# Value bias of the second 8-headed attention added where its transposed heads leave PSUM

## The diff under test

`FOLDED` keeps only the first attention. For the second (`"3a"`, the transposed heads), `T_hi` becomes two activations that add the bias column as they leave PSUM, and `T_lo` two VectorE instructions that add it and subtract the high part. The fold of layer 3, its copy and its own row are gone; `add_row` there waits for the broadcast rows. `WARMED` goes from 7000 to 9500. All five lists are new (here cut to the SP list, the end of VectorE's and a part of GpSimd's).

```diff
 EPS = 1e-5
 MASKED = -1e30
 ALL_MASKED, LEAST = 1e27, 1e-30
-FIRST_ROWS = 2
+FIRST_ROWS = 1
 STEEP, BELOW = 1e28, -5e27
 GREATEST = 3e38
...
 SHIFT = {"0": "ln1_b", "0m": "ln2_b"}
 EARLY = ("k0", "q0")
 DIRECT = {(0, "0")}
-FOLDED = {"o0": 0, "o3": 3}
+FOLDED = {"o0": 0}
+UNFOLDED = ("3a",)
 
 COLUMNS = (("ln1_g", "L0_gnn_ln1_g", C), ("ln1_b", "L0_gnn_ln1_b", C), ("ln2_g", "L0_gnn_ln2_g", C), ("ln2_b", "L0_gnn_ln2_b", C),
...
 STEP = {name: step for steps in STEPS.values() for name, step in steps.items()}
 
 STEP_IN = {("T_full", "0"): (905, 1000), ("T_full", "0m"): (905, 1000), ("T_full", "0a"): (722, 825), ("T_full", "3a"): (722, 825),
-           ("T_hi", "0"): (524, 630), ("T_hi", "0m"): (524, 630), ("T_hi", "0a"): (524, 630), ("T_hi", "3a"): (524, 630), ("T_hi", 3): (524, 630),
+           ("T_hi", "0"): (524, 630), ("T_hi", "0m"): (524, 630), ("T_hi", "3a"): (905, 1000), ("T_lo", "3a"): (760, 840), ("T_hi", 3): (524, 630),
            ("qk_out", 4): (490, 600), 
            ("p_inv", 1): (190, 250), ("p_inv", 2): (190, 250),
...
 WARM = 1500
 SHORT_GAP = 450
 FILLER = 430
-WARMED, FILLER_WARM = 7000, 260
+WARMED, FILLER_WARM = 9500, 260
...
 ORDER = {
     "SP":
-        "load.0.0 load.0.0.1 w_load.1.0 load_cols.0.0 w_load.0.0 load.1.0 load_adj.0.0 load.2.0 w_load.2.0 load_rows.0.0 w_load.3.0 "
-        "w_load.4.0 load_adj.2.0 load.3.0 load_adj.1.0 w_load.4.2 w_load.4.3 w_load.4.1 load_rows.1.0 w_load.5.2 w_load.5.1 w_load.5.3 "
-        "load_adj.3.0 w_load.5.0 w_load.9.0 w_load.6.0 w_load.8.0 w_load.7.0 w_load.11.0 w_load.10.0 w_load.12.0 w_load.13.0 w_load.15.0 "
-        "w_load.14.0 w_load.16.0 w_load.16.0.1 w_load.17.0 w_load.17.0.1 store.1.4 store.2.4 store.0.4 store.3.4 store.3.4.1",
+        "load.0.0 load.0.0.1 load_adj.0.0 w_load.1.0 load_cols.0.0 w_load.0.0 load.2.0 load.1.0 w_load.2.0 w_load.3.0 load.3.0 load_rows.0.0 "
+        "load_adj.1.0 w_load.4.1 load_adj.2.0 load_adj.3.0 w_load.4.0 w_load.4.2 w_load.4.3 w_load.5.1 w_load.5.3 w_load.5.0 w_load.5.2 "
+        "w_load.7.0 w_load.8.0 w_load.9.0 w_load.6.0 load_rows.1.0 w_load.10.0 w_load.11.0 w_load.12.0 w_load.13.0 w_load.15.0 w_load.14.0 "
+        "w_load.17.0.1 w_load.17.0 w_load.16.0.1 w_load.16.0 store.0.4 store.2.4 store.1.4 store.3.4.1 store.3.4",
     "PE":
...
     "DVE":
...
-        "o_add.3.4 o_add.3.4.1 stats.3.4 stats.3.4.1 centre.3.4 centre.3.4.1 rescale.3.4 rescale.3.4.1",
...
+        "centre.0.4 centre.2.4.1 rescale.0.4.1 centre.2.4 p_inv.3.4 rescale.0.4 rescale.2.4 o_add.3.4 rescale.2.4.1 o_add.3.4.1 stats.3.4 "
+        "stats.3.4.1 rescale.1.4 centre.3.4.1 centre.3.4 rescale.3.4.1 rescale.3.4",
     "POOL":
...
-        "w_lo_pool.4.0 T_rest.0.0m norm.1.0 add_row.1.0 w_lo_pool.5.3 w_lo_pool.5.0 w_lo_pool.5.1 v_low.2.0 w_lo_pool.5.2 h_lo.0.0 rstd.1.mid "
-        "h_lo.0.0.1 w_lo_pool.6.0 h_lo.0.0.2 h_lo.0.0.3 w_lo_pool.7.0 norm.2.0 T_rest.1.0m add_row.1.mid w_lo_pool.8.0 rstd.2.mid add_row.3.0 "
-        "h_lo.1.0 v_low.3.0 h_lo.1.0.1 T_rest.2.0m h_lo.1.0.2 w_lo_pool.9.0 h_lo.1.0.3 w_lo_pool.11.0 add_row.2.mid h_lo.2.0 norm.3.0 "
...
+        "add_row.0.0 add_row.1.0 norm.0.0 T_rest.3.0 w_lo_pool.4.1 w_lo_pool.4.0 v_low.1.0 rstd.0.mid w_lo_pool.4.3 w_lo_pool.4.2 norm.1.0 "
+        "T_rest.0.0m v_low.2.0 w_lo_pool.5.1 w_lo_pool.5.3 w_lo_pool.5.2 rstd.1.mid w_lo_pool.5.0 h_lo.0.0 h_lo.0.0.1 h_lo.0.0.2 add_row.2.0 "
+        "T_rest.1.0m h_lo.0.0.3 norm.2.0 add_row.0.mid w_lo_pool.6.0 w_lo_pool.8.0 w_lo_pool.7.0 rstd.2.mid h_lo.1.0 h_lo.1.0.1 w_lo_pool.9.0 "
...
             full = op("T_full", s, l, 0, t, ("load_cols", 0, 0, 0) if l in SHIFT else None)
             hi = op("T_hi", s, l, 0, full)
             return hi, op("T_rest", s, l, 0, hi)
-        hi = op("T_hi", s, l, 0, t)
+        hi = op("T_hi", s, l, 0, t, ("load_cols", 0, 0, 0) if l in UNFOLDED else None)
         full = op("T_full", s, l, 0, t) if l == 4 else None
         return hi, op("T_lo", s, l, 0, hi, full)
 
...
         x = [op("y_add", s, 0, 0, *(("y2", s, 0, i) for i in range(N_TILES)), row)]
         x = one_head(s, 2, one_head(s, 1, x))
         t = split(s, 3, *x)
-        row = op("add_row", s, 3, 0, ("T", s, 3, 0), ("fold_out", 0, 3, 0))
+        row = op("add_row", s, 3, 0, ("T", s, 3, 0), ("load_rows", 1, 0, 0))
         o = attention(s, 3, t)
         x = normalised(s, 3, op("o_add", s, 3, 0, o, row))
         x = one_head(s, 4, x)
...
                         pool.wait_ge(*xn_ready.last(("apply", s, l, g) for g in graphs(s, l)))
                     else:
                         pool.wait_ge(*filled.at(("T", s, l, 0)))
-                    if l in ("0", 3):
+                    if l == "0":
                         pool.wait_ge(*emptied(("fold", 0, int(l), 0)))
                     elif first_of["add_row", l] == op:
                         pool.wait_ge(rows_in[1].sem, 16)
...
                     for c in range(C):
                         mm(flat(op, D), cols[f"bv{l}"][:, c:c + 1].broadcast_to([P, P]), staged(j, 0)[:, c, :], start=c == 0, stop=False)
 
-                    last = mm(flat(op, D), ident[0:1, 0:1].broadcast_to([1, P]), own_rows[0:1, 1 if l else 0, :], start=False, stop=True)
+                    last = mm(flat(op, D), ident[0:1, 0:1].broadcast_to([1, P]), own_rows[0:1, 0, :], start=False, stop=True)
                 elif name == "T":
                     src = xn[s] if l in ("0", "0a", "0m", "3a") else x[s]
                     if l in ("0", "0m"):
...
                     elif l in FULL:
                         act.wait_ge(*emptied(u))
                         activation(xT[s][:, 0], full(s), ACT.Copy).then_inc(hi_taken.sem, 1)
+                    elif l in UNFOLDED:
+                        read(u)
+                        for c in range(C):
+                            last = activation(xT[s][:, 0, c], halves(u)[:, c], ACT.Identity, bias=cols[f"bv{l[0]}"][:, c:c + 1])
+                        last.then_inc(hi_taken.sem, 1)
                     else:
                         read(u)
                         activation(xT[s][:, 0], halves(u), ACT.Copy).then_inc(hi_taken.sem, 1)
...
                 elif name == "T_lo":
                     u = ("T", s, l, 0)
                     dve.wait_ge(*hi_taken.at(("T_hi", s, l, 0)))
+                    if l in UNFOLDED:
+                        dve.wait_ge(cols_in.sem, 16)
+                        for c in range(C):
+                            last = V.scalar_tensor_tensor(out=xT[s][:, 1, c], in0=halves(u)[:, c], scalar=cols[f"bv{l[0]}"][:, c:c + 1],
+                                                          in1=xT[s][:, 0, c].bitcast(F32), op0=ALU.add, op1=ALU.subtract)
+                        taken_by(u, last)
+                        continue
                     low(u, ("T_full" if l == 4 else "T_hi", s, l, 0), xT[s][:, 1], xT[s][:, 0].bitcast(F32))
                 elif name == "v_rest":
                     low(("v", s, l, 0), ("v_hi", s, l, 0), rest(s), v_part(s, l, 0), by_feature)
```

## The computation

```python
def _L2_gnn_ref(x, adj, Wq, bq, Wk, bk, Wv, bv, Wo, bo, gamma, beta):
    q = (x @ Wq + bq).reshape(b, n, H, HD)
    k = (x @ Wk + bk).reshape(b, n, H, HD)
    v = (x @ Wv + bv).reshape(b, n, H, HD)
    scores = jnp.einsum('bhnd,bhmd->bhnm', q, k) * scale
    scores = jnp.where(mask, jnp.float32(-jnp.inf), scores)
    attn = jax.nn.softmax(scores, axis=-1)
    h = jnp.einsum('bhnm,bmhd->bnhd', attn, v).reshape(b, n, d)
    h = h @ Wo + bo
    y = h + x
    return (y - mu) * jax.lax.rsqrt(var + EPS) * gamma + beta

x = _L0_gnn_ref(x, adj, adj, ...)
x = _L1_gnn_ref(x, adj, ...)
x = _L2_gnn_ref(x, adj, ...)
x = _L3_gnn_ref(x, adj, ...)
```

## Baseline

| | |
|---|---|
| time, median of 3 runs | 229.78 us (229.47 to 229.81) |
| the profiled execution | 230.39 us |
| its span, slowest of 8 cores | 228.4 us (cores: 226.6 to 228.4) |
| PE, matmuls | 217.5 us busy, 95% |
| DVE, VectorE | 181.3 us, 79% |
| ACT, ScalarE | 172.1 us, 75% |
| POOL, GpSimd | 125.7 us, 55% |
| granted TensorE clock, mean of the cores | 0.991 to 0.998 |

### Profiler output for the unedited kernel

The page is one execution under the profiler, slowest core; times in us unless marked ns, Lnnn a source line. Parts: engine busy times, 40 slices in busy tenths (PEclk is TensorE's granted clock), DMA queues, the critical chain, the costliest instruction groups (busy, mean ns, idle before and its releaser), DMA issues.

```text
span 228.4 us, 5901 instructions; the slowest of 8 cores (226.6 to 228.4 us)
## 1 busy us (share of the span) xinstructions
PE 217.5 (95%) x2048; PEld 206.6 (90%) x2048; DVE 181.3 (79%) x700; ACT 172.1 (75%) x438; POOL 125.7 (55%) x123
## 2 busy tenths in 40 slices
PE   7899999999999899999999999999999989999990
PEld 6798999899999899999999999899899879998980
DVE  2669899997787542882495579999999999989995
ACT  2558999999999889468668855997896998454630
POOL 2237767889784767525338811471625163768712
PEclk9999999999999999999999999999999999999997
DMA  4761842402121002010000500010000000000014
GB/s 116 230 139 50 180 146 82 123 10 68 49 70 46 3 9 87 0 50 0 0 3 0 114 26 3 3 46 3 0 3 1 3 1 3 1 3 0 0 49 138
DMA packets 10686, 10.61 MB, mean 46 GB/s; under 512 B 801, under 2 KB 10529, under 8 KB 10530
## 3 DMA queue, kind: packets, MB, share of 16 engines
q1 hardware_dynamic: 10658, 10.24, 16.5%
HBM read 9.19 MB, written 1.05 MB: 45 GB/s over the span
## 4 chain that ended last, share of the span: by engine, by line
PE 43%; ACT 28%; DVE 20%; issue 5%; DMA 2%; POOL 1%; DVEq 0%; SPq 0%; POOLq 0%
PE bank L842 20%; ACT e L1104 9%; PE bank L991 8%; PE bank L1021 4%; ACT p L1109 3%; PE bank L932 3%; DVE p L1168 2%; DVE stats L1211 2%; DVE bank L1172 2%; PE bank L892 2%; DVE xn L1266 2%; PE bank L1007 2%; ACT w_w L1057 2%; DVE xn L1237 2%; DVE xT L1168 2%
## 5 line engine op out<-in xcount | busy, mean ns | idle before, releaser
L1172 DVE CUSTOM_DVE_ANT_0 bank<-bank,bias 128x128 f32<-128x128 f32 x152 | 39.0, 320 | 13.4 <-PE bank L1007 11.6
L1104 ACT ACTIVATE e<-bank,neg_max 128x128 f32<-128x128 f32 x128 | 37.3, 421 | 4.4 <-DVE neg_max L1172 4.4
L785 POOL TENSOR_TENSOR rstd<-var_eps,minus_half 128x2 f32<-128x2 f32 (+1 forms) x26 | 17.9, 688 | 40.2 <-DVE var_eps L1218 39.4
L842 PE MATMUL bank<-xT,w_w 128*128 128x256 f32 x240 | 35.7, 288 | 0.1
L842 PEld LDWEIGHTS bank<-xT,w_w 128*128 128x128 f32 x240 | 30.8, 189 | 0.6 <-ACT xT L1072 0.3
L804 POOL TENSOR_TENSOR x<-x,rows_all 128x512 f32<-128x512 f32 x16 | 20.8, 1303 | 16.3 <-PE bank L932 16.2
L842 PE MATMUL bank<-w_o,xT 128*128 128x256 f32 x192 | 29.5, 290 | 0.0
L991 PE MATMUL bank<-w_w,hT 128*128 128x256 f32 x192 | 28.6, 288 | 0.0
L842 PEld LDWEIGHTS bank<-w_o,xT 128*128 128x128 f32 x192 | 24.9, 189 | 0.3 <-issue 0.2
L842 PE MATMUL bank<-xT,w_q 128*128 128x256 f32 x144 | 25.0, 292 | 0.2 <-DVE xn L1168 0.2
L991 PEld LDWEIGHTS bank<-w_w,hT 128*128 128x128 f32 x192 | 24.5, 189 | 0.2
(11 more groups left out here) (98 smaller groups left out, 540.1 us busy)
## 6 DMA issues: line engine op xcount, KB each, us to landing
stage<-in_L_gnn_w SPq DMA_DIRECT2D x8, 256.0 KB, 3.2
rows_all<-in_rows SPq DMA_DIRECT2D x1, 1280.0 KB, 10.5
x<-in_x SPq DMA_DIRECT2D x3, 256.0 KB, 6.0
out<-x SPq DMA_DIRECT2D x3, 256.0 KB, 2.7
adj<-in_adj SPq DMA_DIRECT2D x4, 128.0 KB, 5.6
stage<-in_L_gnn_WcT SPq DMA_DIRECT2D x2, 256.0 KB, 2.8
stage<-in_L_gnn_Wo SPq DMA_DIRECT2D x2, 256.0 KB, 2.7
x<-in_x SPq DMA_DIRECT2D x2, 128.0 KB, 3.0
```

What stands on the lines that cost most here:

```text
L785: nc.gpsimd.tensor_tensor(rstd[s][:, g], var_eps[s][:, g], minus_half[:, g], ALU.pow).then_inc(rstd_ready.sem, 1)
L842: last = mm(dst, *pair, start=n == m == c == 0, stop=n == len(PAIRS) - 1 and c == C - 1, skip_group_check=True)
L1104: last = activation(e[:, item(s, l, i) % E_RING, g, :], by_block(u)[:, g], ACT.Exp, scale=-1.0, bias=neg_max[turn(s, l)][:, b, n:n + 1])
L1172: return V.tensor_tensor_reduce(out=scores, in0=scores, in1=mask, op0=ALU.add, op1=ALU.min, scale=-scale, scalar=least, accum_out=neg)
```

## A guess before measuring

TensorE was taken to bound the kernel where the change acts. 229.8 - 1.5 (fold) - 0.5 (warming) + 0.3 (bias) + 0.4 (tail) = 228.5, less about 0.5 (new lists): 228.0 us, range 226.3 to 229.8.

## Measured

Run time went up by 1.7%.

| | before | after |
|---|---|---|
| time, median of 6 runs each | 229.63 us | 233.31 us |
| ratio, 95% interval | | 1.0172 (1.0132 to 1.0211) |
| span of a core, median of the 8, profiled execution | 227.1 us | 230.4 us |
| TensorE busy, core 0 | 216.1 us | 215.8 us |
| VectorE busy, core 0 | 181.5 us | 184.5 us |

A forecast was written before the change was run, and what follows sets the result against it.

The forecast's parts named there:

- A product taken off TensorE's list shortens the span by nearly its length: Second fold at 142.23 us, on the chain of waits: TensorE being the bound, removing it was to save 1.48 us.
- No price for moved phases: The forecast said the new lists move much that no row prices, and gave that no size of its own.
- The bias costs 0.3 us: VectorE's low part of the heads becomes two instructions: 0.8 us in all, 0.3 us counted as lost, 160 to 200 us.
- Fewer warming products give 0.5 us: Start, 7.88 to 10.44 us: five to seven fewer warming products, 1.1 to 1.5 us, of which 0.5 us was counted.
- The tail loses 0.4 us to one more rescaling: Tail, before VectorE runs alone at 225.27 us: one more rescaling, half a pair's 0.87 us, was to cost 0.4 us.
- The new lists give 0.5 us back: First stream's early masks and a fuller TensorE list at 10 to 18 us were to give back about 0.5 us.
- The strongest way to slower: the row broadcast arrives late: Broadcast issued near 55 us lands at about 65 or later, holding GpSimd's splits and products 2 us or so: 230.8 us.

## Afterwards

### Why the prediction was wrong

Faster by 1.8 us was forecast, 228.0 us; the kernel takes 233.31 us against 229.63. **The main cause is the new order of the operations in the five lists, 2.6 of the 3.7 us, of which that of the last 30 us, put into the old lists alone, costs 1.6.** With the new computation and the old lists the kernel takes 230.71 us; with nothing but the operations from about 201 us on in the new order, 232.3 us, 1.6 us more. The lists ahead of that add 1.0 us, the removal of the fold 0.6 us and the bias on the heads 0.5 us. Counted the other way, the changed kernel with the old order from 199 us on takes 232.2 us, so that the end's share is 1.1 us and that of the lists ahead 1.5.

- *A product taken off TensorE's list shortens the span by nearly its length.* This step failed, and it carried the forecast. With the fold alone taken out (no bias, old lists), the kernel is 0.6 us slower than before (230.22 against 229.63 us, ratio 1.0032, 1.0016 to 1.0047), where 1.5 us faster was counted. The share of busy time had been read as the limit: from 160 to 200 us TensorE shows 38.99 of 40 us, but VectorE 39.74, and the forecast quoted both. The chain of waits did run through the fold at 142 us, yet turned to VectorE at 152 and lay mostly on it until 174, so that 1.5 us gained ahead of it was used up in waiting: the first product behind the fold came 1.5 us earlier, the second 0.8 us, and the transposition at 149.4 us 0.4 us later.
- *No price for moved phases.* That the removal costs instead of giving nothing is, by the trace, VectorE's waiting for GpSimd. Two of its instructions, of 0.16 and 0.48 us before, took 1.21 and 1.49 us on all eight cores, each having been issued less than 0.1 us behind the start of a GpSimd instruction of 1.27 us on SBUF, and the late transposition at 149.77 us had waited 0.57 us for the second of them. From there to the end the loss was not followed by a run of its own. The Trainium skill, in "SBUF — State Buffer", section "Who interferes with whom", says that a VectorE instruction with two SBUF inputs, or a `tensor_scalar` in a two-port mode, and a GpSimd instruction that reads SBUF block each other for the whole of whichever came first. By that rule, the trace agrees: one of the delayed instructions reads two tiles in SBUF, the other is a `tensor_scalar` (in which mode no run shows), and neither came to its end before GpSimd's had, at 144.2 and 149.4 us.
- *The bias costs 0.3 us.* The mechanism was right, and the size may have been too: four pairs of 0.87 us in place of single instructions of 0.68 us are 0.8 us of VectorE in a stretch where it is full, and 0.5 us of them showed (230.71 against 230.22 us). By the ratios of the two kernels it is 0.3 us, by the median spans of their profiled executions 0.8.
- *Fewer warming products give 0.5 us.* They give nothing: with the threshold put back, the changed kernel takes 233.18 us. On core 0 the first product starts at 8.07 us behind twelve warming instructions in the kernel before and at 8.06 us behind six in the changed one, where TensorE stands idle for 0.53 us until ScalarE's split is there; on the other cores it waits 0.66 to 1.64 us. The forecast had read the slowest core, where the twelve ran until 10.09 us; there the product did come at 8.22 us in the changed kernel, but the kernel is not faster by it.
- *The tail loses 0.4 us to one more rescaling.* The list, which was in the diff, has two of them there, and the price of one was right: VectorE ends 4.4 us behind the last product in place of 3.6, and the stores take 0.2 us more, so the tail is 1.0 us longer (6.9 for 5.9). With the two moved ahead of the last additions the tail is 6.5 us, but the time stays at 233.32 us, the last product ending 0.4 us later in that execution.
- *The new lists give 0.5 us back.* They cost 2.6 us (233.31 against 230.71 us), and this is the largest miss. The lists of the end were in the diff and could be read. GpSimd has two row additions, 2.52 us, between the third stream's normalisation and the last one's, where the old list had none, and VectorE applies the last normalisation only behind the third stream's split, another stream's addition and a reciprocal, which the old list had after it. What could not be read is that the new end leaves VectorE of core 0 1.0 us idle from 180 to 206 us and 0.7 us in waits for GpSimd that the old end did not have. Which one engine's list does it was not separated, as the five are fitted to one another, nor which part of the lists ahead of 201 us costs its 1.0 us.
- *The strongest way to slower: the row broadcast arrives late.* The kernel did become slower, but not by this. The broadcast is issued at 54.6 us, lands 8.5 us later, and the addition that needs it runs at 65.7 us straight behind GpSimd's instruction before it; none of the 3.7 us is a wait for it on core 0.

### What to carry to other kernels

When two engines both look full over a stretch, as TensorE with 38.99 and VectorE with 39.74 of 40 us did here, look in the chain of waits for the one that waits for nobody, and count work taken off the other as zero until an experiment with that removal alone says otherwise. Neither busy time is to be taken as it stands: TensorE's hides short gaps, and VectorE's holds waits for GpSimd, as in the instruction of 1.21 us that takes 0.16. Price every added instruction on the full engine at its whole length. A new order at the end of a kernel deserves to be read as closely as new instructions: follow the last stream's normalisation on each engine and see what has been put ahead of it, since little behind it can absorb the delay.

### What the runs showed of the hardware that was not expected

- A VectorE instruction on 128x2 elements took 1.21 us in place of 0.16 when GpSimd's 1.27 us instruction had started 0.08 us earlier; with the two starting together (143.44 and 143.44 in the kernel before) VectorE's took 0.16. A shift of a tenth of a microsecond decided over 1 us.
- The clock. In the changed kernel's profiled execution, TensorE of core 5 was busy for 1.39 of the 4 us from 12 to 16 us, and the granted clock over the next 4 us was 0.59, so partly at the lower level of 1.2 GHz; the core ended 2.8 us behind the median one. Core 0, busy for 3.02 of the 4 us, kept 1.00:

```profile
12.00:16.00 4.00, 1.39 (x10) 0.98 0.75 229
16.00:20.00 4.00, 4.00 (x40) 0.59 0.22 71
...
12.00:16.00 4.00, 3.02 (x45) 1.00 0.84 204
16.00:20.00 4.00, 4.00 (x28) 1.00 0.59 109
```

  TensorE of core 5 had waited there twice, 1.3 us each, for VectorE's normalised `x`, and VectorE in part for the load of it. Whether the old amount of warming products prevents this was not settled: with the later threshold a single core fell 2.5 us or more behind the median one in 5 of 14 executions, with the threshold put back in the changed kernel in none of 4, which is too few to tell.
